# A graph attention and mixture-of-experts kernel: the score pass over runs of 1536 edges, with the source rows added by the gather

## The chip, the cores and the metric

The kernel runs on one core of a Trainium2 chip. The metric is the device time in microseconds of one execution; the median of three runs of the kernel before is 5319.39 us. Five engines work side by side, each with its own instruction stream, and meet through semaphores: TensorE (PE in the profile; PEld is its weight load), VectorE (DVE), ScalarE (ACT), GpSimd (POOL) and SyncE (SP, which only starts DMAs here). DMAs are moved by 16 engines that all queues share.

## What is computed

`x` has 12500 rows of 256 floats; 200000 edges, sorted by target, name a source row and a target row each.

```python
f = layernorm(x)
z = (f @ W_s.T)[src] + (f @ W_t.T)[dst]
z = where(z >= 0, z, 0.2 * z)
e = (z @ W_attn.T)[:, 0]
alpha = softmax of e over all edges with the same src
x = x + segment_sum(f[src] * alpha, dst) @ W_fc.T + b_fc
f = layernorm(x)
x = x + the two best of six experts (256-256-256-256, relu), weighted by a router
```

## The kernel before, in words

Nodes are padded to 12544, which is 98 blocks of 128. There are four stages, each an `nc.Block` that ends when all its engines are done.

*Setup* (L130 to 220) loads weights and finds for each block the edge at which it begins, `window_starts`.

*Projection* (L223 to 353) goes through the blocks in 14 rounds of 7. DVE normalises, PE turns the block (L299) and multiplies it by `w_s` (L308), ACT copies both products out of PSUM (L327, L331), and two DMAs store them: `ft_table` (the turned rows) from SP and `ps_table` (the source projection) from ACT.

*Score pass* (L359 to 694). Each block has one window: 2304 edges from its first one, as 18 slots of 128 edges (a slot is a column `k` of the index tile, one edge per partition). A window has 9 pairs of slots, and pairs `q` run over two windows per loop step. Per slot POOL gathers 128 rows of `ps_table` by an indirect DMA (L444), from an index column `sc_idx`; a ring of 6 pairs of `ps_rows` holds them. PE multiplies the one-hot matrix of the slot's targets with the block's target rows (L493), which puts each edge's target row into PSUM, and for two pairs of three it adds the gathered rows with an identity matmul (L498). For the third pair DVE adds them (L663). ACT takes the sum of each row (L556) and the absolute value (L558 or L552); DVE multiplies by the sign of the attention weights and sums (`dot`, L581). From the plain sum and this one `score` (L614 to 619) makes `e_all`. The target rows come from `block_product` (L472), one matmul over `w_t_fc` per block that gives both the target projection and the features times `W_fc`; ACT keeps it (L540) and stores both.

Beside that runs the sum of the exponentials per source node: DVE splits the source number into high and low part (L591, L592), compares both with `iota` into `hi_hot` (L625) and `lo_hot` (L639), ACT weighs `hi_hot` by the exponentials (L531), and PE adds the products up (L459). DVE also compares the window's targets, which a DMA has spread to all partitions (`sc_dst_row`, L418), with the node number into `one_hot` (L607). POOL's stream in this stage has nothing but gathers, ahead of each pair a wait (`hold`) for the ring. SP loads each window one ahead.

*Verdict and tail* (L697 to 763): the largest and smallest score and the number of edges found decide `fits`, and maxima and sums of the nodes are stored into two more columns of `feat_table`. If `fits` is 0, a slow path over all edges follows; with these inputs it is 1.

*Mixing pass* (L937 to 1583): per window POOL gathers 18 x 128 rows of `feat_table` (L1009), DVE makes the weighted one-hot (`alpha_hot`, L1038) from `e_all`, PE sums (L1047), and in between PE runs router and experts of the blocks before (L1092 to L1245).

## Time and profile before

| | |
|---|---|
| median of 3 runs | 5319.39 us (5317.01 to 5319.52) |
| span of the profiled execution | 5316.0 us |
| PE busy | 4714.1 us, 89% |
| POOL busy | 3651.7 us, 69% |
| DVE busy | 2869.0 us, 54% |
| ACT busy | 2426.9 us, 46% |
| moved by DMA | 693.76 MB, 131 GB/s in the mean |

The span runs from the first to the last instruction; the device time of a run lies some 3.4 us above it. A busy share is a mean over stages that differ, so the rows below are read stage by stage. A busy time on POOL is the time in which it writes the descriptors of a gather, not the time in which the rows move. "Idle before" with a releaser says what ended the wait of an engine; "issue" is a pause for which the trace shows no reason.

### The profile page before, as it was taken

The numbers are of one execution on the slowest core, as the hardware profiler recorded it, in microseconds if no ns is written. First come the engines' busy times: TensorE is split into PE (matmuls) and PEld (weight loads), VectorE is DVE, ScalarE is ACT, GpSimd is POOL, SyncE is SP. The second block draws the span as 40 slices with busy tenths as digits, with TensorE's granted clock in tenths as the row PEclk, the third lists the DMA queues.
The fourth block names the chain that finished last, engine by engine and source line by source line (L and its number), as shares of the span: only waits on it lengthen the run. The fifth ranks groups of instructions, "written<-read, shape, count | busy, mean of one in ns | idle before, by whom it ended". The sixth has DMA issues, their size and how long they took to land. (4 is left out here: it accounts for less than half of the span.)

```text
span 5316.0 us, 86742 instructions
## 1 busy us (share of the span) xinstructions
PE 4714.1 (89%) x21865; PEld 4065.4 (76%) x21865; DVE 2869.0 (54%) x11386; ACT 2426.9 (46%) x7219; POOL 3651.7 (69%) x3540
## 2 busy tenths in 40 slices
PE   6788888888888888888847999999999999999999
PEld 4577777777777777777746888888888888888887
DVE  5466666666666666666643444444454444444443
ACT  3456566556565566555632333333333333333333
POOL 0377777777777777777747766666666667666662
PEclk9899999999999999999978999999999999999999
DMA  6655555555555555555554333333333333333331
GB/s 196 196 154 153 153 154 156 154 155 153 154 154 159 153 152 153 152 154 155 156 106 111 107 105 104 106 106 105 105 106 109 102 105 106 105 106 105 105 106 44
DMA packets 370866, 693.76 MB, mean 131 GB/s; under 512 B 139005, under 2 KB 245265, under 8 KB 358286
## 3 DMA queue, kind: packets, MB, share of 16 engines
q0 software_dynamic: 169376, 464.48, 31.1%
q1 hardware_dynamic: 159118, 190.33, 12.0%
q10 hardware_dynamic: 42336, 38.55, 2.1%
q8 instruction: 13, 0.21, 0.0%
q14 instruction: 23, 0.19, 0.0%
HBM read 628.73 MB, written 64.33 MB: 130 GB/s over the span
## 5 line engine op out<-in xcount | busy, mean ns | idle before, releaser
L444 POOL DMA_INDIRECT ps_rows<-ps_table,sc_idx x1764 | 1971.2, 1117 | 721.7 <-issue 478.6
L1009 POOL DMA_INDIRECT f_rows<-feat_table,mx_idx x1764 | 1676.8, 951 | 838.0 <-issue 509.7
L498 PE MATMUL pt_rows<-ps_rows,ident 128*128 128x256 f32 x2352 | 785.5, 418 | 410.1 <-DMA ps_rows<-ps_table,sc_idx 409.7
L493 PE MATMUL pt_rows<-pt_out_block,one_hot 128*128 128x256 f32 x3528 | 1143.8, 426 | 0.8 <-ACT pt_out_block L540 0.8
L493 PEld LDWEIGHTS pt_rows<-pt_out_block,one_hot 128*128 128x128 f32 x3528 | 920.5, 314 | 38.3 <-issue 2.8
L1047 PE MATMUL agg_bank<-f_rows,alpha_hot 128*128 128x256 f32 x3528 | 862.4, 383 | 89.0 <-DVE alpha_hot L1038 83.4
L1218 ACT ACTIVATE h_t<-layer_bank,eb 128x256 f32<-128x256 f32 x1176 | 486.1, 469 | 860.3 <-PE layer_bank L1210 593.2
L498 PEld LDWEIGHTS pt_rows<-ps_rows,ident 128*128 128x128 f32 x2352 | 478.1, 210 | 499.4 <-DMA ps_rows<-ps_table,sc_idx 458.5
L1047 PEld LDWEIGHTS agg_bank<-f_rows,alpha_hot 128*128 128x128 f32 x3528 | 660.2, 190 | 210.9 <-DVE alpha_hot L1038 107.4
L556 ACT ACTIVATE unused<-pt_rows 128x256 f32<-128x256 f32 x1176 | 440.9, 380 | 654.2 <-PE pt_rows L498 654.1
L663 DVE SCALAR_TENSOR_TENSOR z<-ps_rows,pt_rows 128x256 f32<-128x256 f32 x588 | 224.3, 418 | 901.9 <-PE pt_rows L493 832.8
L581 DVE SCALAR_TENSOR_TENSOR z<-z,w_sign 128x256 f32<-128x256 f32 x1764 | 661.5, 420 | 0.2 <-ACT z L552 0.2
L459 PEld LDWEIGHTS node_sums<-hi_hot,lo_hot 128*128 128x128 f32 x3528 | 527.6, 206 | 78.7 <-issue 50.3
L1210 PE MATMUL layer_bank<-f_t,ew 128*128 128x256 f32 x2352 | 564.7, 383 | 0.9 <-ACT h_t L1218 0.9
L1229 PE MATMUL layer_bank<-h_t,ew 128*128 128x256 f32 x2352 | 555.6, 379 | 0.0
L531 ACT ACTIVATE hi_hot<-hi_hot,weight 128x98 f32<-128x98 f32 x1764 | 532.5, 375 | 0.0
L459 PE MATMUL node_sums<-hi_hot,lo_hot 128*128 128x98 f32 x3528 | 506.8, 284 | 4.6 <-ACT hi_hot L531 4.6
L1210 PEld LDWEIGHTS layer_bank<-f_t,ew 128*128 128x128 f32 x2352 | 438.5, 190 | 73.5 <-issue 15.9
L1229 PEld LDWEIGHTS layer_bank<-h_t,ew 128*128 128x128 f32 x2352 | 442.5, 190 | 60.1 <-ACT h_t L1218 0.3
L1038 DVE TENSOR_SCALAR alpha_hot<-iota,mx_local,alpha 128x128 f32<-128x128 f32 x1764 | 484.7, 362 | 3.5
L558 ACT ACTIVATE z<-pt_rows 128x512 f32<-128x512 f32 x588 | 351.3, 597 | 0.0
L1253 DVE SCALAR_TENSOR_TENSOR mixed<-f_bank,share,mixed 128x256 f32<-128x256 f32 x294 | 128.3, 477 | 372.2 <-PE f_bank L1245 372.2
(155 smaller groups left out, 4557.9 us busy)
## 6 DMA issues: line engine op xcount, KB each, us to landing
sc_dst_row<-in_dst SPq DMA_DIRECT2D x98, 1152.0 KB
ps_rows<-ps_table,sc_idx POOLq DMA_INDIRECT x1764
f_rows<-feat_table,mx_idx POOLq DMA_INDIRECT x1764, 2.8
x_in<-in_x SPq DMA_DIRECT2D x98, 128.0 KB, 2.7
ps_table<-proj ACTq DMA_DIRECT2D x98, 128.0 KB, 2.4
ft_table<-f_t SPq DMA_DIRECT2D x98, 128.0 KB, 2.3
ft_block<-ft_table SPq DMA_DIRECT2D x98, 128.0 KB
pt_table<-pt_out_block ACTq DMA_DIRECT2D x98, 128.0 KB
```

The source lines that it names most:

```text
L444: gp.indirect_dma_start(ps_rows[r][:, j, :], None, ps_table, bass.IndirectOffsetOnAxis(ap=idx[h][:, k:k + 1], axis=0)).then_inc(gathered[r ...
L459: last = pe.matmul(node_sums[:, 0:blocks], lo_hot[h][:, k, :], hi_hot[h][:, k, :], start=ends and b == 0 and k == 0, stop=ends and b == bl ...
L493: last = pe.matmul(pt_rows[r][:, j * D:(j + 1) * D], one_hot[h][:, k::SLOTS], pt_out_block[h][:, 0:D], start=True, stop=not on_pe)
L498: last = pe.matmul(pt_rows[r][:, j * D:(j + 1) * D], ident[:, :], ps_rows[q % pair_ring][:, j, :], start=False, stop=True)
L531: last = act.activation(hi_hot[h][:, k, :], hi_hot[h][:, k, :], ACT.Copy, scale=weight[h][:, k:k + 1])
L581: last = dve.scalar_tensor_tensor(z[r][:, j, :], z[r][:, j, :], (1 - NEG_SLOPE) / 2, w_sign[:, :], ALU.mult, ALU.mult, accum_out=e_all[:, ...
L1009: gp.indirect_dma_start(f_rows[h][:, k, :], None, feat, bass.IndirectOffsetOnAxis(ap=idx[h][:, k:k + 1], axis=0)).then_inc(gathered[h], 16)
L1038: last = dve.tensor_scalar(alpha_hot[h][:, k, :], iota[:, :], local[h][:, k:k + 1], alpha[h][:, k:k + 1], ALU.is_equal, ALU.mult)
L1047: last = pe.matmul(agg_bank[h][:, 0:D], alpha_hot[h][:, k, :], f_rows[h][:, k, 0:D], start=k == 0, stop=k == SLOTS - 1)
L1210: last = pe.matmul(layer_bank[0][:, half * D:(half + 1) * D], ew1[:, e * KD + k, half * P:(half + 1) * P], f1_t[:, k, :], start=k == 0, st ...
L1218: last = act.activation(to[:, half, :], layer_bank[layer][:, half * D:(half + 1) * D], ACT.Relu, bias=bias[:, e * KD + half:e * KD + half ...
L1229: last = pe.matmul(layer_bank[1][:, half * D:(half + 1) * D], ew2[:, e * KD + k, half * P:(half + 1) * P], h1_t[e % 2][:, k, :], start=k = ...
```

## The change

The score pass no longer goes by windows of a block. The edges are cut into 132 runs ("stretches") of 1536, the last ones padded, of 12 slots each, two stretches to a span of 24 slots: 66 spans, 33 loop steps. A stretch takes its targets from the 128 nodes that begin with its first edge's target; their numbers (`bases`) are read in setup, stored and read back by SP, which loads the 128 target rows from `pt_table`.

- Projection computes both parts, source and target (`w_st`, two banks), with two more columns each (258 instead of 256), and stores three tables: `ft_table`, `ps_table`, `pt_table`. The weights are multiplied by the absolute attention weights; the two columns carry 0.2 times the plain sum and its negative, so that one `max(z, 0)` times `w_sign`, summed, is the score.
- Per slot PE makes one product of one-hot and target rows (258 columns). ACT copies it into a ring of 12 `z` tiles. POOL's gather adds the source rows to the `z` tile (`compute_op=ALU.add`); it waits for ACT's copy once per two slots. DVE makes one `scalar_tensor_tensor` with an accumulator per slot.
- The identity matmul, the sums and absolute values on ACT and the adds on DVE are gone. The features times `W_fc` are three products of 256 columns per step (`block_features`).
- On DVE all `tensor_scalar` and copies inside the loop become `tensor_tensor` or `scalar_tensor_tensor`, with a column spread as second input.
- Scores are stored to `e_flat` span by span, and the mixing pass loads each window's scores as a third load beside sources and targets. Experts' weights are loaded early in the score pass instead of at its end.
- `fits` also asks that no block has more than 2304 edges, for which setup reads the starts back.

```diff
# projection: PE, ACT, SP
-                            last = pe.matmul(product[l % banks][:, 0:D], f_t[l][:, k, :], w_s[:, k, :], start=k == 0, stop=k == KD - 1)
+                            for part in range(2):
+                                last = pe.matmul(product[l % product_banks][part][:, 0:FW], f_t[l][:, k, :], w_st[:, k, part, :],
+                                                 start=k == 0, stop=k == KD - 1)
...
-                        act.activation(proj[l][:, :], product[l % banks][:, 0:D], ACT.Copy).then_inc(proj_ok, 1)
+                        for part in range(2):
+                            last = act.activation(proj[l][:, part, :], product[l % product_banks][part][:, 0:FW], ACT.Copy)
+                        last.then_inc(proj_ok, 1)
...
+                            sp.wait_ge(proj_ok, r * lanes + l + 1)
+                            sp.dma_start(rows_of(pt_table, r, l), proj[l][:, 1, :]).then_inc(proj_stored[l], 16)
...
# score pass, POOL
+                        for q in range(STEP_SLOTS):
+                            h, r, n = q // SPAN_SLOTS, q % ring, STEP_SLOTS * g + q
+                            if q % SPAN_SLOTS == 0:
+                                hold(gp, idx_in[h], 16 * (g + 1))
+                            if q % 2 == 0:
+                                hold(gp, z_ok, n + 2)
+                            k = q % SPAN_SLOTS
+                            gp.indirect_dma_start(z[r][:, :], None, ps_table,
+                                                  bass.IndirectOffsetOnAxis(ap=idx[h][:, k:k + 1], axis=0),
+                                                  compute_op=ALU.add).then_inc(gathered[r // 2], 16)
...
# PE
+                            if not first or q >= z_ring:
+                                pe.wait_ge(z_ok, n - z_ring + 1)
+                            pe.matmul(pt_rows[r][:, 0:FW], one_hot[h][:, part * STRETCH + k:(part + 1) * STRETCH:TILES],
+                                      pt_block[h][:, part, :], start=True, stop=True).then_inc(pt_ok, 1)
...
# ACT
+                            act.wait_ge(pt_ok, n + 1)
+                            if not first or q >= ring:
+                                act.wait_ge(dot_ok, n - ring + 1)
+                            act.activation(z[r][:, :], pt_rows[q % z_ring][:, 0:FW], ACT.Copy).then_inc(z_ok, 1)
...
# DVE
+                    def dot(g, q, r):
+                        if q % 2 == 0:
+                            dve.wait_ge(gathered[r // 2], 32 * (STEP_SLOTS // ring * g + q // ring + 1))
+                        dve.scalar_tensor_tensor(z[r][:, :], z[r][:, :], 0.0, w_sign[:, :],
+                                                 ALU.max, ALU.mult, accum_out=e_all[:, bass.ds(STEP_SLOTS * g + q, 1)]).then_inc(dot_ok, 1)
...
-                        dve.tensor_scalar(one_hot[h][:, cols], dst_row[h][:, cols], node_id[:, bass.ds(2 * g + h, 1)], None,
-                                          ALU.is_equal).then_inc(one_hot_ok, 1)
+                        dve.tensor_tensor(one_hot[h][:, some], dst_row[h][:, some],
+                                          node_of[:, bass.ds(PARTS * (2 * g + h) + part, 1)].to_broadcast([P, STRETCH]),
+                                          ALU.is_equal).then_inc(one_hot_ok, 1)
...
# SP
+                        hold(sp, score_ok, b + 1)
+                        sp.dma_start(span_of(e_flat, b), e_all[:, bass.ds(b * SPAN_SLOTS, SPAN_SLOTS)].rearrange("p (j k) -> p j k", j=PARTS)).then_inc(e_stored, 16)
...
# mixing pass
-                load_window(sp, start, idx[h][:, :], dst_cols[h][:, :], loaded[h])
+                load_window(sp, start, ((idx[h][:, :], a["src"]), (dst_cols[h][:, :], a["dst"]), (e_cols[h][:, :], e_flat)), loaded[h])
```

In a span the order on DVE is: scores of the span before at slot 1, `hi_hot` at slot 2, thirds of `lo_hot` at slots 4, 7 and 10, the opening of the next span at slot 14, its two one-hot compares at slots 16 and 20, and a dot at each slot.

## Rows read from the trace of the kernel before

**Rows 1.** Stages: length, then busy us (count) per engine, clock, DMA, GB/s.

```profile
37.00:193.00 156.00, 129.34 (x586) 93.98 (x584) 81.66 (x303) 68.48 (x209) 0.00 (x0) 1.00 0.74 240
...
204.60:2712.90 2508.30, 2097.01 (x9711) 1843.89 (x9710) 1569.44 (x6343) 1492.55 (x5162) 1971.19 (x1764) 0.93 0.51 154
2712.90:2775.60 62.70, 15.03 (x100) 14.23 (x98) 21.47 (x44) 9.73 (x36) 0.04 (x1) 0.65 0.64 85
...
2850.00:5316.00 2466.00, 2448.59 (x11390) 2093.67 (x11388) 1161.52 (x4578) 847.02 (x1802) 1620.38 (x1705) 1.00 0.37 102
```

**Rows 2.** The page's groups: count, busy us, mean ns, idle us before.

```profile
L444 POOL DMA_INDIRECT ps_rows<-ps_table,sc_idx x1764 | 1971.2, 1117 | 721.7 <-issue 478.6
L1009 POOL DMA_INDIRECT f_rows<-feat_table,mx_idx x1764 | 1676.8, 951 | 838.0 <-issue 509.7
L498 PE MATMUL pt_rows<-ps_rows,ident 128*128 128x256 f32 x2352 | 785.5, 418 | 410.1 <-DMA ps_rows<-ps_table,sc_idx 409.7
```

**Rows 3.** POOL's waits, 204 to 2713 us: total us, times, longest.

```profile
POOL ps_rows L444 <- issue: 478.6, 1571, 0.3
POOL ps_rows L444 <- DMA ft_block<-ft_table: 199.2, 49, 184.5
```

**Rows 4.** POOL in order of time, score pass: start us, us.

```profile
1499.22 0.94 POOL L444 DMA_INDIRECT ps_rows<-ps_table,sc_idx  x1 [0.30 <-issue]
...
1507.98 1.25 POOL L444 DMA_INDIRECT ps_rows<-ps_table,sc_idx  x1 [0.30 <-issue]
...
1511.21 1.12 POOL L444 DMA_INDIRECT ps_rows<-ps_table,sc_idx  x1 [0.30 <-issue]
...
1516.38 1.14 POOL L444 DMA_INDIRECT ps_rows<-ps_table,sc_idx  x1 [0.30 <-issue]
...
1521.58 2.38 POOL L444 DMA_INDIRECT ps_rows<-ps_table,sc_idx  x1 [0.30 <-issue]
```

**Rows 5.** DVE in the same stretch.

```profile
1507.47 0.95 DVE L639 TENSOR_TENSOR lo_hot<-src_pos,iota 128x768 f32<-128x768 f32 x1
...
1511.05 0.42 DVE L581 SCALAR_TENSOR_TENSOR z<-z,w_sign 128x256 f32<-128x256 f32 x1
...
1511.39 0.82 DVE L607 TENSOR_SCALAR one_hot<-sc_dst_row,node_id 128x1152 f32<-128x1152 int32 x1
...
1516.29 0.42 DVE L581 SCALAR_TENSOR_TENSOR z<-z,w_sign 128x256 f32<-128x256 f32 x1
...
1521.16 1.99 DVE L625 TENSOR_TENSOR hi_hot<-src_pos,iota 128x1764 f32<-128x1764 f32 x1
```

**Rows 6.** DMA, 500 to 2500 us: packets, MB, share; the gather's issues.

```profile
q0 software_dynamic: 67300, 183.86, 32.0%
q1 hardware_dynamic: 44928, 103.69, 16.3%
q10 hardware_dynamic: 22464, 20.46, 2.9%
...
ps_rows<-ps_table,sc_idx POOLq DMA_INDIRECT x1403
```

**Rows 7.** The projection in order of time, one block, ACT and PE.

```profile
109.55 0.38 ACT L327 ACTIVATE f_t<-turned 128x256 f32<-128x256 f32 x1 [0.68 <-ACT proj L331]
...
109.98 1.13 PE L308 MATMUL product<-w_s,f_t 128*128 128x256 f32 x4
...
110.88 0.38 ACT L327 ACTIVATE f_t<-turned 128x256 f32<-128x256 f32 x1 [0.68 <-ACT proj L331]
```

**Rows 8.** End of the score pass in order of time, ACT and PE.

```profile
2721.81 4.92 ACT L531 ACTIVATE hi_hot<-hi_hot,weight 128x98 f32<-128x98 f32 x18
...
2726.87 4.23 PE L459 MATMUL node_sums<-hi_hot,lo_hot 128*128 128x98 f32 x36 [2.72 <-ACT hi_hot L531]
```

**Rows 9.** Mixing pass: POOL's wait for loads, and one load's issue.

```profile
POOL f_rows L1009 <- DMA mx_dst<-in_dst: 252.8, 48, 6.3
...
2773.10 0.37 SPq L83 DMA_DIRECT2D mx_dst<-in_dst  x1
```

More of the change, by code:

```diff
@@ L50, in gat_moe @@
     groups = blocks // 2
-    windows = blocks * SLOTS
+    spans = -(-n_edges // SPAN)
+    stretches = spans * PARTS
+    cols = spans * SPAN_SLOTS
+    all_windows = -(-n_edges // WIN)
+    assert spans % 2 == 0 and all_windows * SLOTS <= cols and all_windows * WIN <= spans * SPAN
     x_g = a["x"].rearrange("(g h p) c -> g p h c", h=2, p=P)
@@ L510, in _ @@
-                    block_product(0, 0)
+                                block_features(g, FEAT_AT.index(q), first)
+                            pair = q % SPAN_SLOTS // 2
+                            if not first and q % 2 and pair >= HOT_FROM:
+                                at = (pair - HOT_FROM) * HOT_SLOTS
+                                add_exps(2 * g + h - 2, h, range(at, at + HOT_SLOTS))
                     step(0, True)
                     step(1, False)
-                    with pe.Fori(2, groups - 1) as g:
+                    with pe.Fori(2, steps - 1) as g:
@@ L514, in _ @@
                         step(g, False)
-                    step(groups - 1, False, False)
+                    step(steps - 1, False)
                     for h in range(2):
-                        add_exps(blocks - 2 + h, h, range(SLOTS))
+                        add_exps(spans - 2 + h, h, range(SPAN_SLOTS))
                 @block.scalar
@@ new lines, in open_span @@
+                        if not first:
+                            dve.wait_ge(lo_hot_ok, 3 * (b - 1))
+                        for part, op in ((0, ALU.logical_shift_right), (1, ALU.bitwise_and)):
+                            dve.tensor_tensor(src_part[h][:, part, :], idx[h][:, :], shifts[:, part:part + 1].to_broadcast([P, SPAN_SLOTS]),
+                                              op).then_inc(part_ok, 1)
+                        dve.wait_ge(open_ok, 3 * b + 1)
+                        dve.scalar_tensor_tensor(at_least[h][:, :], local[h][:, :], 0.0, ones[:, 0:SPAN_SLOTS],
+                                                 ALU.is_ge, ALU.mult).then_inc(open_ok, 1)
@@ new lines, in step @@
+                        for q in range(STEP_SLOTS):
+                            h, k, b = q // SPAN_SLOTS, q % SPAN_SLOTS, 2 * g + q // SPAN_SLOTS - 1
+                            if more or h == 0:
+                                if k == OPEN_AT:
+                                    open_span(g + h, 1 - h, first and h == 0)
+                                if k in PART_AT:
+                                    one_hot_part(g + h, 1 - h, PART_AT.index(k))
+                            dot(g, q, q % ring)
+                            if first and h == 0:
+                                continue
+                            if k == SCORE_AT:
@@ L674, in step @@
                                     first_maximum()
[L675 removed]
+                            if k == HI_AT:
                                 hi_rows(b, 1 - h, first or (isinstance(g, int) and g == 1 and h == 0))
                                 less(b, 1 - h)
[L678 to L682 removed]
+                            if k in LO_AT:
+                                lo_rows(1 - h, LO_AT.index(k))
+                    open_span(0, 0, True)
+                    for part in range(PARTS):
+                        one_hot_part(0, 0, part)
                     step(0, True)
                     step(1, False)
[L685 removed]
+                    with dve.Fori(2, steps - 1) as g:
                         step(g, False)
[L687 to L692 removed]
+                    step(steps - 1, False, False)
+                    score(spans - 1, 1)
+                    hi_rows(spans - 1, 1, False)
+                    less(spans - 1, 1)
                     for third in range(3):
                         lo_rows(1, third)
[L697 removed]
+            masked = lo_hot[0][:, :, :].rearrange("p k n -> p (k n)")[:, 0:cols]
+            gaps = hi_hot[0][:, :, :].rearrange("p k n -> p (k n)")[:, 0:cols]
             extreme = at_least[0]
```

532 lines of the change are left out of this document (257 added, 275 removed).

## The prediction, before the change was run

> **What bounds the kernel now.** I read the stages first [rows 1]: one row is a stretch of the execution, and what matters in it is how many of its microseconds each engine was busy. The score pass, from the first gather of `ps_rows` to the end of the last, takes 2508.3 us, nearly half of the span. TensorE (PE) has the most busy time there, 2097.01 us, and invites the thought that it is the bound. The costliest groups [rows 2] and what GpSimd (POOL) waited for [rows 3] say otherwise. POOL is busy 1971.2 us with 1764 gathers of 1117 ns, and between two gathers it pauses 0.30 us, whatever the trace names as releaser; of its 199.2 us of waiting for DMA, 184.5 is the one wait ahead of the first gather, and the 48 others share 14.7 us, 0.31 each, the same pause. So POOL never waits for work: 2508.3 / 1764 = 1.422 us per gather is the pass. PE's own big wait is for those gathers: 409.7 us at L498 [rows 2].
>
> What is in these 1.422 us? In order of time [rows 4], an undisturbed gather takes 0.94 or 0.95 us, with the 0.30 pause a period of 1.25. Others take 1.12, 1.14, 1.25, even 2.38. VectorE (DVE) beside them [rows 5] explains each: a gather needs something about 0.14 us after its start, and if DVE is then inside an instruction with two SBUF inputs, the gather stands until that ends and needs 0.81 us more. The `hi_hot` compare ends at 1521.16 + 1.99 = 1523.15, and the gather of 1521.58 ends at 1523.96. The `lo_hot` compare ends at 1508.42, the gather of 1507.98 at 1509.23. The dot product L581 of 1516.29 ends at 1516.71, the gather of 1516.38 at 1517.52. The one-hot compare L607, which has one SBUF tensor and a column of scalars, does not do it: it runs from 1511.39 to 1512.21, and the gather of 1511.21 still ends at 1512.33, held only by the dot that ends at 1511.47. In the mean this standing costs 1.117 - 0.95 = 0.167 us per gather, 3.0 per window of 18.
>
> The mixing pass is PE's: 2448.59 us of 2466 [rows 1].
>
> **Part 1, fewer gathers.** 98 windows of 18 become 66 spans of 24: 1584 gathers instead of 1764. At an unchanged 1.422 us that is 180 x 1.422 = 256 us less.
>
> **Part 2, DVE beside the gathers.** Its long instructions get longer and one kind changes sides. `hi_hot` goes from 18 x 98 to 24 x 98 columns: 1.99 x 24/18 = 2.6 us. A third of `lo_hot` goes from 768 to 1024 columns: 0.95 becomes 1.22. The one-hot compare becomes a `tensor_tensor` over 1536 columns with two SBUF inputs; by the rate of `lo_hot` and `hi_hot` (about 1.04 us per 1000 columns, plus 0.15) 1.75 us, twice per span. An instruction of length d, met at random by a gather every T, costs d x d / 2T while it is shorter than T, and d - T/2 when longer. That gives 1.99 - 0.71 = 1.28 for today's `hi_hot` and 0.32 for each `lo_hot`, 2.2 per window; the 0.8 left of 3.0 are dots, 0.04 each. With T = 1.5: `hi_hot` 1.85, three `lo_hot` 1.5, two one-hots 2.0, 24 dots 1.0, together 6.35 us per span or 0.26 per gather, up from 0.17. T = 0.95 + 0.30 + 0.26 = 1.51. I keep 1.45 to 1.58 as ends, since the meetings fall into phases that this average does not see.
>
> The Trainium skill (SBUF — State Buffer, § Who interferes with whom) has `tensor_scalar` able to enter a two-port mode that blocks GpSimd, and a two-input DVE instruction contend with GpSimd's reads. The second half is what the rows show; the first half would make the new form of the one-hot a saving, and the row of 1511.39 speaks against that.
>
> **Part 3, the gather that adds.** No row shows one. From below, it does what the gather does now, 128 rows of one index column; rows of 1032 bytes cost the same as rows of 1024 (951 ns at L1009, where DVE disturbs less [rows 2]), and I see no reason for less than that. From above, POOL's 0.81 us after the held point is all descriptor writing and doubles: 2.32 us per gather. I take the lower end, because it is the nearest row for the same index count, and keep the upper for the rivals. On the DMA engines the gather queue takes 32.0% of 16 engines in 2000 us for 1403 gathers [rows 6], 7.3 engine-us each; if reading the target too doubles it, 14.6. The other queues take 16.3% and 2.9%, 79 engine-us per window (1403 / 18 = 78 windows), at most 105 per span, 4.4 per gather. 
>
> **Part 4, work that goes away beside the bound.** The identity matmul (785.5 us of PE, L498 [rows 2]), the two ACT passes and DVE's adds go; ACT gets one copy per slot. PE, ACT and DVE were covered by POOL and stay so; all this pays nothing directly. POOL now waits for ACT's copy (`z_ok`) with 12 slots in hand, some 18 us against a loop of landing, dot and copy of a few us: nothing, unless gathers land later than 12 us after their issue; behind a late `z_ok` stand all later gathers, for whose rows DVE's dots wait, and behind the dots DVE's compares for the next span, for which PE waits. SP stores scores and loads two `pt_block`s; behind its wait for the scores stand only loads a span ahead.
>
> Part 1 to 4: 1584 x 1.51 = 2392 us, 116 less.
>
> **Part 5, projection.** It takes 156 us now for 98 blocks, 1.59 each [rows 1], paced by ACT's chain, f_t copies 1.33 us apart [rows 7], with a bubble per round of seven. After it PE makes eight passes instead of four (source and target rows), at the mixing pass's rate (11390 instructions in 2448.59 us, 0.215 [rows 1]) 1.72 us, up to 0.25 each by the 1.13 us of four [rows 7]; with the transposes' 0.3 that is 2.0 to 2.3 per block, more than ACT's 1.33 + 0.28 for a second copy. With 0.2 of bubble 2.25 x 98 = 220 us: +64. If ACT paced, +27; at 2.3 and with the third store of 129 KB in the way, +90.
>
> **Part 6, ends.** Setup: `bases` and the start row go out and come back before the block ends, about 4 us more. Score start: the first gather must now wait for the one-hot (1.75), a matmul and ACT's copy, which the old first gather did not, and for a larger `dst_row`: +6. Score tail: ACT weighs 24 instead of 18 columns (18 take 4.92) and PE adds 48 instead of 36 products (4.23) after the last dot [rows 8]: +1.6 and +1.4, with small savings +3. Mixing: a third load of 9 KB ahead of POOL's wait. POOL waits there up to 6.3 us in 48 of 98 windows, 252.8 us in all [rows 9], while PE is full, so I cost it at +1; without that cover one more issue of 0.37 us [rows 9] per window would be 36 us.
>
> Sum: -116 + 64 + 4 + 6 + 3 + 1 = -38. Against the span of 5316.0 that is 5278; the runs' median lies 3.4 us above the span, so **5281 us**. With T from 1.45 to 1.58 and projection from +27 to +90, this case spans 5150 to 5420 at its corners, mostly 5190 to 5370.
>
> **Rivals.**
> 1. *The adding gather costs POOL more.* The place is L444's successor, the price 1584 us per us of gather. The sum above turns at +38 / 1584 = 0.024 us per gather: beyond that the change is a loss. Half of the upper end, +0.4, gives 5281 + 634 = 5915; +0.1 gives 5440; the full 0.81 some 6560. For it: an add needs a second source. Against: part of the 0.81 us is not per row.
> 2. *The DMA engines become the bound.* If an added row takes three times a copied one, (21.9 + 4.4) / 16 = 1.64 us per gather, 2600 us and 5490. For it: the burst of `dst_row` already starves PE. Against: two thirds of the engines' time is free of gathers now.
> 3. *The standing falls instead of rising.* If gathers start just as DVE is idle, because DVE now waits for the same landings, the standing is 0.15 and T = 1.40: 2218 us and 5107. For it: DVE has less to do per slot. Against: the long compares are met whatever the phase.
> 4. *It is a wash.* T = 1.534 cancels everything else. The slimmer PE, ACT and DVE then show in the rows and not in the time.
>
> **How the numbers follow.** The forecast case (the add is free for POOL, T 1.45 to 1.58) gets 0.60; about two thirds of it lies below 5306. Rival 1 gets 0.25, rival 2 0.06, rival 3 0.09; rival 4 lies within the forecast case. Faster by over 0.2% (about what a measurement of this kernel can tell from no change, 11 us): 0.42 + 0.09 = 0.51. Within 0.2%: 0.10. Slower: 0.08 from the forecast case, 0.31 from rivals 1 and 2, together 0.39. The range goes from 5170, which leaves out most of rival 3, to 5650, which takes in rival 2 and the small prices of rival 1 and leaves out an add that costs over 0.23 us. The likeliest case's own range is 5190 to 5370.
>
> **What would show it.** In the profile after, the gather group has 1584 rows; its shortest ones tell part 3: 0.95 us as now, or more. Its mean should be 1.20 us with pauses of 0.30; pauses above that mean POOL waits for `z_ok`, rival 2's sign, as is a DMA share near 1. Gathers of 2.5 us or more should stand beside `hi_hot`, and gathers of 1.5 beside the one-hots. The projection should last 220 us with PE never waiting for ACT. The mixing pass should keep its 2466 us. The forecast is wrong if the shortest gather is over 1.0 us.

## The result, and the profile after

The changed kernel takes 6504.0 us (6500.6 to 6507.6) where the kernel before takes 5319.0: a ratio of 1.2226, interval 1.221 to 1.2241. It is slower by 1185 us, where 38 us less had been forecast, and it lies far above the range's end of 5650. Its profiled execution has a span of 6498.8 us, 1182.8 more than before's 5316.0.

First the stages, by windows of the execution (length, then busy us and count of PE, PEld, DVE, ACT and POOL, granted clock, DMA share, GB/s), to be read against [rows 1]:

```profile
37.00:264.00 227.00, 201.52 (x980) 166.71 (x980) 83.73 (x318) 103.04 (x308) 0.00 (x0) 1.00 0.73 222
284.26:3891.23 3606.97, 1607.13 (x6677) 1480.95 (x6675) 1295.46 (x4141) 996.23 (x3306) 2622.27 (x1584) 0.70 0.59 100
...
4031.00:6497.00 2466.00, 2451.91 (x11383) 2095.29 (x11381) 1158.49 (x4575) 845.82 (x1802) 1623.54 (x1703) 1.00 0.38 103
```

The second line is the score pass, from the first gather of `z` to the end of the last. It took 2508.3 us before and takes 3607.0 now. PE, DVE and ACT are each busy for less than half of it; POOL is busy for 2622 of it, though it has fewer gathers. The projection is 71 us longer, the mixing pass keeps its 2466 us. In one table, beside the forecast and beside an experiment that comes below (the changed kernel without the add and without POOL's wait):

| us against before | forecast | after | without add and wait |
|---|---|---|---|
| first gather starts later (setup, projection, start) | +74 | +79.7 | +80.8 |
| score pass | -116 | +1098.7 | -97.7 |
| from the last gather to the end | +4 | +4.4 | +6.7 |
| span | -38 | +1182.8 | -10.2 |

All of the miss is in the score pass. Its groups on the page (count, busy us, mean ns, idle us before and its main releaser), which answer to [rows 2]:

```profile
L519 POOL DMA_INDIRECT z<-ps_table,sc_idx x1584 | 2622.3, 1655 | 1247.9 <-ACT z L621 847.4
L568 PE MATMUL pt_rows<-pt_block,one_hot 128*128 128x258 f32 x3168 | 1212.7, 525 | 1990.4 <-ACT z L621 1197.9
L1046 POOL DMA_INDIRECT f_rows<-feat_table,mx_idx x1764 | 1682.3, 954 | 831.9 <-issue 507.9
...
L592 ACT ACTIVATE weight<-weight 128x24 f32<-128x24 f32 x66 | 14.7, 223 | 1482.1 <-DVE weight L699 1482.1
```

The gather of the score pass takes 1655 ns in the mean, before 1117; that of the mixing pass, which does not add, is at 954 as good as unchanged (951). And POOL now waits for ACT's copies: of the 847.4 us, 263.2 are ahead of the first gather, 584 lie inside the pass, and the pauses of 0.30 that the trace happens to put down to ACT are among them. Taken over all pauses of the pass, the time above 0.31 us each is 501.9 us. In order of time (start us, us, idle before):

```profile
2036.01 1.54 POOL L519 DMA_INDIRECT z<-ps_table,sc_idx  x1 [0.30 <-issue]
2037.86 1.54 POOL L519 DMA_INDIRECT z<-ps_table,sc_idx  x1 [0.30 <-issue]
2039.70 1.54 POOL L519 DMA_INDIRECT z<-ps_table,sc_idx  x1 [0.30 <-issue]
2041.55 1.54 POOL L519 DMA_INDIRECT z<-ps_table,sc_idx  x1 [0.30 <-issue]
2043.39 1.54 POOL L519 DMA_INDIRECT z<-ps_table,sc_idx  x1 [0.30 <-issue]
2052.88 1.87 POOL L519 DMA_INDIRECT z<-ps_table,sc_idx  x1 [7.95 <-ACT z L621]
```

Two things stand here against [rows 4]. An undisturbed gather takes 1.54 us and not 0.946, with the same pause of 0.30: 0.594 us more for each of 1584, 941 us. And once per span, always at its slot 6, POOL waits some 8 us. This happens in 65 of the 66 spans (the first has no exponentials before it), 7.7 us above the usual pause in the mean: 502 us, or 0.317 us per gather. Per gather the balance is then: +0.594 for the shortest, +0.317 for the waits, and -0.056 because gathers now stand less beside DVE (1.655 - 1.540 = 0.115, before 0.171). That makes 1.422 + 0.855 = 2.277, and 1584 x 2.277 = 3607.

What POOL waits for at slot 6 is in the same stretch of the other engines:

```profile
2039.45 0.38 SPq L493 DMA_DIRECT2D sc_dst_row<-in_dst  x1
...
2048.39 0.43 DVE L644 SCALAR_TENSOR_TENSOR z<-z,w_sign 128x258 f32<-128x258 f32 x1 [7.22 <-DMA z<-ps_table,sc_idx]
2048.75 2.60 DVE L690 TENSOR_TENSOR hi_hot<-src_part,iota 128x2352 f32<-128x2352 int32 x1
2051.27 0.23 DVE L699 SCALAR_TENSOR_TENSOR weight<-e_all,taken_off,limits 128x24 f32<-128x24 f32 x1
...
2051.54 0.22 ACT L592 ACTIVATE weight<-weight 128x24 f32<-128x24 f32 x1 [22.69 <-DVE weight L699]
2051.70 0.66 ACT L621 ACTIVATE z<-pt_rows 128x258 f32<-128x258 f32 x2
```

ACT's stream has the exponentials of the span before (L592) at slot 6, and the copies for slot 7 and later stand behind them. The exponentials wait for `weight` from DVE (L699), which DVE makes after the dot of slot 2, behind `hi_hot`; and the dot of slot 2 waits until the gathers of slots 2 and 3 have landed. So POOL's gather of slot 6, which needs the copies of slots 6 and 7, cannot start before the landing of slot 3, although the ring has 12 tiles. From the end of that gather's issue (2039.70 + 1.54 = 2041.24) to the start of slot 6 (2052.88) are 11.64 us; the gathers of slots 4 and 5 with their pauses fill 3.69 of them, and 7.95 are left. In the 11.64 the landing has the largest part, 7.15 us. Counted from its start that gather lands after 8.69 us, where the median from issue to landing is 3.9: SP has just issued the loads for the next span, 1.5 MB of them `sc_dst_row`.

My theory from this: two costs, the add in the gather, paid on POOL (0.594 us each), and ACT's order, which turns a landing delayed by the burst into a wait of POOL. The rivals: that the gather is long because of something else in the new layout, and that the burst of loads alone makes the wait.

### The profile page after: what moved, and what is told of

Same layout as the page of the kernel before. It is cut to its first block and busy times, and to the rows that moved or that the text cites. A ratio compares the mean times of both kernels' runs of the same rounds, so it can differ in the third digit from the quotient of the medians.

```text
span 6498.8 us, 77493 instructions
## 1 busy us (share of the span) xinstructions
PE 4301.0 (66%) x19187; PEld 3777.2 (58%) x19187; DVE 2596.9 (40%) x9192; ACT 1961.9 (30%) x5455; POOL 4309.2 (66%) x3366
## 3 DMA queue, kind: packets, MB, share of 16 engines
q0 software_dynamic: 312800, 442.50, 38.6%
## 5 line engine op out<-in xcount | busy, mean ns | idle before, releaser
L519 POOL DMA_INDIRECT z<-ps_table,sc_idx x1584 | 2622.3, 1655 | 1247.9 <-ACT z L621 847.4
L568 PE MATMUL pt_rows<-pt_block,one_hot 128*128 128x258 f32 x3168 | 1212.7, 525 | 1990.4 <-ACT z L621 1197.9
L568 PEld LDWEIGHTS pt_rows<-pt_block,one_hot 128*128 128x128 f32 x3168 | 977.5, 363 | 2079.7 <-ACT z L621 1222.5
L644 DVE SCALAR_TENSOR_TENSOR z<-z,w_sign 128x258 f32<-128x258 f32 x1584 | 625.4, 426 | 2301.7 <-DMA z<-ps_table,sc_idx 2301.7
L621 ACT ACTIVATE z<-pt_rows 128x258 f32<-128x258 f32 x1584 | 576.3, 387 | 1154.3 <-PE pt_rows L568 735.8
L600 ACT ACTIVATE hi_hot<-hi_hot,weight 128x98 f32<-128x98 f32 x1584 | 477.6, 374 | 0.0
L592 ACT ACTIVATE weight<-weight 128x24 f32<-128x24 f32 x66 | 14.7, 223 | 1482.1 <-DVE weight L699 1482.1
L1282 PE MATMUL layer_bank<-ew,h_t 128*128 128x256 f32 x1176 | 277.7, 379 | 0.0
L1282 PE MATMUL f_bank<-ew,h_t 128*128 128x256 f32 x1176 | 277.7, 379 | 0.0
L1290 DVE SCALAR_TENSOR_TENSOR mixed<-layer_bank,share,mixed 128x256 f32<-128x256 f32 x294 | 128.7, 479 | 321.9 <-PE layer_bank L1282 321.8
```

Of the source, the lines that this page charges most:

```text
L519: gp.indirect_dma_start(z[r][:, :], None, ps_table, bass.IndirectOffsetOnAxis(ap=idx[h][:, k:k + 1], axis=0), compute_op=ALU.add).then_inc ...
L568: pe.matmul(pt_rows[r][:, 0:FW], one_hot[h][:, part * STRETCH + k:(part + 1) * STRETCH:TILES], pt_block[h][:, part, :], start=True, stop=T ...
L621: act.activation(z[r][:, :], pt_rows[q % z_ring][:, 0:FW], ACT.Copy).then_inc(z_ok, 1)
L644: dve.scalar_tensor_tensor(z[r][:, :], z[r][:, :], 0.0, w_sign[:, :], ALU.max, ALU.mult, accum_out=e_all[:, bass.ds(STEP_SLOTS * g + q, 1) ...
L1282: last = pe.matmul(down_bank(e)[:, h * D:(h + 1) * D], h2_t[e % 2][:, k, h * P:(h + 1) * P], ew3[:, e * KD + k, :], start=k == 0, stop=k = ...
```

## Experiments: the two costs

**Without the add.** The gather overwrites `z`, all else is as in the changed kernel; the target rows are then missing from the scores.

```diff
-                                                  bass.IndirectOffsetOnAxis(ap=idx[h][:, k:k + 1], axis=0),
-                                                  compute_op=ALU.add).then_inc(gathered[r // 2], 16)
+                                                  bass.IndirectOffsetOnAxis(ap=idx[h][:, k:k + 1], axis=0)).then_inc(gathered[r // 2], 16)
```

> The changed kernel, its gather without the add: it overwrites the target rows, so they are missing from the scores. Theory: the 0.594 us by which the shortest gather grew (0.946 to 1.540) is the price of the add on POOL and nothing else. Then the shortest gather is 0.95 again, and 1584 x 0.594 = 941 us go: 5563 us, somewhat more if the standing beside DVE rises again with the shorter period (at most to the predicted 0.26 per gather, +230), and the wait of some 7.6 us at slot 6 of each span stays. Rival: the gather is long because of what else is new around it (rows of 1032 bytes, rings of 12 single tiles, a wait at every second gather); then it stays at 1.5 us and the time near 6504.

Measured: 5488 us, 1.0305 times before (1.0265 to 1.0346). The group on its page:

```profile
L519 POOL DMA_INDIRECT z<-ps_table,sc_idx x1584 | 1792.7, 1132 | 1063.1 <-ACT z L620 686.0
```

Two of its gathers, the second behind the wait at slot 6:

```profile
2026.13 0.95 POOL L519 DMA_INDIRECT z<-ps_table,sc_idx  x1 [0.30 <-issue]
2032.01 0.94 POOL L519 DMA_INDIRECT z<-ps_table,sc_idx  x1 [4.92 <-ACT z L620]
```

The undisturbed gather is back at 0.946 us: the price is the add's, and neither the 1032 bytes of a row nor the new ring causes it. The mean of 1.132 holds 0.186 of standing. The wait at slot 6 stays in 65 spans, but it is shorter than had been expected, 4.85 us above the pause, since the dot of slot 2 starts earlier: 4.1 us after the start of the gather of slot 3, in the changed kernel 8.7 (medians of the spans). The sum comes out: 6504 - 941 - 65 x 2.9 + 1584 x (0.186 - 0.115) = 5487.

**Exponentials later.** ACT's exponentials go from slot 6 to slot 13, the weighing from 3 rows in each of 8 pairs to 4 rows in each of 6.

```diff
-        HOT_FROM, HOT_SLOTS = 4, 3
+        HOT_FROM, HOT_SLOTS = 6, 4
...
-                                if q % SPAN_SLOTS == 6:
+                                if q % SPAN_SLOTS == 13:
```

> The changed kernel with ACT's exponentials and weighing moved from slot 6 (weighing 3 rows at each of 8 pairs) to slot 13 (4 rows at each of 6 pairs). Theory: the wait of 7.6 us that POOL has once per span at slot 6 comes from ACT's order: its copy for slot 7 stands behind the exponentials, which wait for DVE's work of slot 2. Moved to slot 13 nothing of ACT stands in the way, POOL's ring of 12 gives it the lead it needs, the waits shrink to a fifth or less, and 400 to 500 us go: about 6040 us. Rival: the wait is made by the burst of the next span's loads (DMA share 1.00 for 12 us), which delays landings whatever ACT does; then the wait stays, at this or another slot, and the time is above 6400.

Measured: 6084 us, 1.1424 times before (1.1391 to 1.1457). POOL's waits (us in total, times, longest):

```profile
POOL z L519 <- issue: 380.9, 1250, 0.3
POOL z L519 <- ACT z L621: 365.8, 334, 263.6
```

263.6 us are the wait ahead of the first gather; the 102.2 left are 333 pauses of 0.31. The wait is gone, with the burst of loads still in place, so ACT's order was needed for it. The gain is 420 and not 502 us because the standing rises from 0.115 to 0.164 per gather: `hi_hot` used to fall into POOL's wait, where it held nobody; now a gather stands beside it in 65 spans.

**Without the burst.** Exponentials at slot 6 as in the changed kernel, but from the third span on only 64 columns of the target numbers are loaded, and the one-hots compare old numbers.

```diff
-                            sp.dma_start(dst_row[h][:, :], a["dst"][bass.ds(b * SPAN, SPAN)].partition_broadcast(P)).then_inc(loaded[h], 16)
+                            sp.dma_start(dst_row[h][:, :] if first else dst_row[h][:, 0:64],
+                                         a["dst"][bass.ds(b * SPAN, SPAN if first else 64)].partition_broadcast(P)).then_inc(loaded[h], 16)
```

> The changed kernel, exponentials at slot 6 as there, but from the third span on only 64 of the 1536 columns of the target indices are loaded, so the 1.5 MB load per span is gone (the one-hots compare old numbers). Theory: the wait of 7.7 us per span is made by ACT's order alone and stays, 6 to 7.7 us, shorter only by what the burst delays a landing: 6380 to 6504. Rival: the burst makes it; then the wait falls under 2 us, and 66 x 6 = 400 us go: about 6100.

Measured: 6268 us, between the two expectations. One of the 65 waits:

```profile
2033.20 1.54 POOL L520 DMA_INDIRECT z<-ps_table,sc_idx  x1 [0.30 <-issue]
2038.89 1.87 POOL L520 DMA_INDIRECT z<-ps_table,sc_idx  x1 [4.15 <-ACT z L622]
```

The waits are 4.07 us above the pause in the median, with the burst 7.7. The dot of slot 2 starts 5.1 us after the start of the gather of slot 3, with the burst 8.7. So I had put too much on ACT's order alone: about half of each wait is there without the burst, and the other 3.6 us, 236 us of the kernel, are the delay of the landing by the burst. The burst's half reaches POOL only through the order, as the run before shows.

**Both edits.** Gather without the add, exponentials at slot 13: the diffs of those two experiments together, so the target rows are again missing from the scores.

> Both edits together: the gather without the add (target rows missing from the scores) and ACT's exponentials at slot 13. This is the case that the forecast described: 0.95 us per gather and no wait for ACT's copies. If its other terms were right the score pass takes 1584 x 1.51 = 2392 us and the whole 5281; if the standing beside DVE is nearer to the 0.115 us seen in the changed kernel, 1.37 per gather and about 5060. Rival: another wait ends last once these two are gone (the loads' burst, DVE's dots); then the pauses between gathers stay above 0.30 us and the time is above 5400.

Measured: 5314 us, 0.9984 times before (0.9973 to 0.9996). This is the kernel that the forecast had described. The gather's group on its page, then its score pass as a window (columns as above):

```profile
L519 POOL DMA_INDIRECT z<-ps_table,sc_idx x1584 | 1925.6, 1216 | 749.2 <-issue 386.9
```

```profile
285.42:2695.97 2410.55, 1572.03 (x6676) 1455.26 (x6675) 1287.66 (x4134) 1022.86 (x3305) 1925.64 (x1584) 0.79 0.53 149
```

The standing is 1.216 - 0.946 = 0.270, forecast 0.26; the period 2410.55 / 1584 = 1.522, forecast 1.51. With the two costs out, the longer projection and the longer standing eat up nearly all that the fewer gathers give: 10 us are left, and not the 38 that were forecast. By the table above, the other 28 are 18 in the score pass, 7 ahead of it and 3 behind it.

**The add alone, in the kernel before.** Its gather adds into tiles that are zeroed once; the source rows are scaled by 0.001.

```diff
+                                                      compute_op=ALU.add).then_inc(gathered[r], 16)
+                    for r in range(pair_ring):
+                        gp.memset(ps_rows[r][:, :, :], 0.0).then_inc(ps_zeroed, 1)
...
+                        act.activation(proj[l][:, :], product[l % banks][:, 0:D], ACT.Copy, scale=0.001).then_inc(proj_ok, 1)
```

> The kernel before with one thing of the change: its gather adds into its tile instead of overwriting it. The tiles are zeroed once and the source rows scaled by 0.001, so sums of many rows stand in place of one row. Theory: the price belongs to the add, 0.594 us for each of 1764 gathers: shortest gather 1.54, +1048 us less some standing, 6370 (6250 to 6400), with the score pass at 3500 us and POOL's pauses still at 0.30. Rival: the price belongs to the new layout; then the gather stays at 0.95 and the time within 30 us of 5319.

Measured: 6280 us, 1.1792 times before (1.1758 to 1.1827). An undisturbed gather:

```profile
1500.05 1.54 POOL L445 DMA_INDIRECT ps_rows<-ps_table,sc_idx  x1 [0.30 <-issue]
```

It takes 1.54 us here too, pauses stay at 0.30, and the pass grows by 959 us, or 0.544 for each of 1764 gathers, since the standing falls to 0.121. The price goes with the add and with nothing else of the change.

## Experiments: what the add's price hangs on

Two kernels take the exponentials at slot 13 and let every second gather overwrite, so that both prices stand side by side. In one a gather moves half of the columns, in the other half of the rows.

```diff
-                            gp.indirect_dma_start(z[r][:, :], None, ps_table,
+                            gp.indirect_dma_start(z[r][:, 0:FW // 2], None, ps_table.rearrange("n (t c) -> (n t) c", t=2),
...
-                                                  compute_op=ALU.add).then_inc(gathered[r // 2], 16)
+                                                  **({} if q % 2 else {"compute_op": ALU.add})).then_inc(gathered[r // 2], 16)
```

> The changed kernel with the later exponentials, and gathers that move 129 columns of a row instead of 258; every second one overwrites instead of adding (so the scores hold parts of rows only). Theory, the add's 0.594 us is descriptor work of POOL, so much per row: half as wide, the adding gathers still take 1.54 us and the overwriting ones 0.946. Rival, it goes with the bytes: then adding gathers take about 0.95 + 0.30 = 1.24 us. The mean period is then half of 1.84 and half of 1.25, some 1.55 and the standing; the time about 5500 (theory) or 5250 (rival).

```diff
-                            gp.indirect_dma_start(z[r][:, :], None, ps_table,
-                                                  bass.IndirectOffsetOnAxis(ap=idx[h][:, k:k + 1], axis=0),
+                            gp.indirect_dma_start(z[r][0:P // 2, :], None, ps_table,
+                                                  bass.IndirectOffsetOnAxis(ap=idx[h][0:P // 2, k:k + 1], axis=0),
```

> As the run with half the columns, but with whole rows and 64 instead of 128 of them; every second gather overwrites. It splits each price into a fixed part and a part per row. Theory, the add's price is per row and there is no fixed part to it: the adding gathers of 64 rows are longer than the overwriting ones by half of 0.594, 0.30 us. Rival, the add has a fixed price of a gather: still 0.59 us longer. If the 0.81 us of work behind the point where a gather is held were all per row, the overwriting gather would take 0.14 + 0.40 = 0.54 us.

Measured: 5698 us with half the columns, 5557 with half the rows, one run of each, so the argument goes by the gathers and not by these times. The 5698 lie above the 5500 that the theory had given: the mean gather is 1466 ns, 0.21 us above the middle of its two kinds, and so much standing had not been allowed for. First two gathers with half the columns, then two with half the rows, each time the adding one first:

```profile
1504.14 1.54 POOL L519 DMA_INDIRECT z<-ps_table,sc_idx  x1 [0.30 <-ACT z L621]
1505.98 0.98 POOL L519 DMA_INDIRECT z<-ps_table,sc_idx  x1 [0.31 <-issue]
```

```profile
1499.68 1.40 POOL L519 DMA_INDIRECT z<-ps_table,sc_idx  x1 [0.31 <-ACT z L621]
1501.39 0.93 POOL L519 DMA_INDIRECT z<-ps_table,sc_idx  x1 [0.30 <-issue]
```

Bytes hardly matter to POOL: at half the width the adding gather still takes 1.54 us, the plain one 0.98. Rows matter more to the add than to the plain gather. With 64 rows the adding gather takes 1.402 and the overwriting one 0.926, so the add costs 0.476 instead of 0.594, where the theory of a price per row had asked for 0.30. If the price goes up evenly with the rows, these four numbers make about 0.36 us of the add's price fixed for a gather and 0.24 the part of its 128 rows; of the plain gather only 0.04 goes with the rows. What POOL does in the fixed part, no view shows.

The price lies behind the point at which DVE holds a gather. In the changed kernel, one of DVE's compares and the gather beside it:

```profile
2005.09 1.22 DVE L704 TENSOR_TENSOR lo_hot<-src_part,iota 128x1024 f32<-128x1024 int32 x1
...
2005.68 2.05 POOL L519 DMA_INDIRECT z<-ps_table,sc_idx  x1 [0.30 <-issue]
```

The compare ends at 2006.31 and the gather at 2007.73, 1.42 us later, where a plain gather needs 0.81.

## Experiments: the standing beside DVE, and a version that is faster

**One-hot by scalars.** The run of both edits with the one-hot compare in its old form.

```diff
-                        dve.tensor_tensor(one_hot[h][:, some], dst_row[h][:, some],
-                                          node_of[:, bass.ds(PARTS * (2 * g + h) + part, 1)].to_broadcast([P, STRETCH]),
-                                          ALU.is_equal).then_inc(one_hot_ok, 1)
+                        dve.tensor_scalar(one_hot[h][:, some], dst_row[h][:, some],
+                                          node_of[:, bass.ds(PARTS * (2 * g + h) + part, 1)], None,
+                                          ALU.is_equal).then_inc(one_hot_ok, 1)
```

> The run of both edits (gather without the add, exponentials at slot 13), with the one-hot compare as it was before: one SBUF tensor and a column of scalars instead of two SBUF tensors. Theory: a compare with two SBUF inputs holds a gather and this form does not. In the run of both edits the gathers of slots 18 and 22, beside the two compares, take 1.95 and 2.37 us, and those after them 1.15 and 0.97: together 2.6 us more than 0.95 each. They go to 0.95 to 1.1, 66 x 2.4 = 158 us less: 5156 (5140 to 5200). Rival: the form of the compare does not matter to POOL, or the new form blocks it as well; then 5300 to 5314 stays.

Measured: 5216 us, 0.9799 times before (0.9765 to 0.9833), 99 us less than with both edits and not 158. DVE's compare and the gather beside it:

```profile
1541.41 1.02 DVE L673 TENSOR_SCALAR one_hot<-sc_dst_row,node_of 128x1536 f32<-128x1536 int32 x1
...
1541.57 1.68 POOL L519 DMA_INDIRECT z<-ps_table,sc_idx  x1 [0.30 <-issue]
```

The compare ends at 1542.43, the gather 0.82 us after it: it was held, by an instruction with one SBUF tensor. The form is cheaper because it is shorter (1.02 us instead of 1.75), not because it lets gathers pass. The trace of before shows the same for five gathers, all in its first 307 us, a place that I had not read:

```profile
304.08 0.82 DVE L607 TENSOR_SCALAR one_hot<-sc_dst_row,node_id 128x1152 f32<-128x1152 int32 x1
304.18 1.53 POOL L444 DMA_INDIRECT ps_rows<-ps_table,sc_idx  x1 [0.30 <-issue]
```

304.90 + 0.81 = 305.71, the gather's end. In [rows 4, 5] the gather of 1511.21 was already standing beside a dot when the one-hot came; by the times it got its turn at the dot's end, ahead of the one-hot.

The Trainium skill (SBUF — State Buffer, § Who interferes with whom) counts `tensor_scalar` among the instructions that can take the port pair shared with GpSimd and lock it out until they end. This case agrees, with the 1.68 us above; the prediction had held one row against it.

**Counts in PSUM.** The run of both edits, and the row of counts that `hi_hot` and `lo_hot` compare with lies in PSUM (with four instead of six PSUM tiles for the target rows).

```diff
-                                          iota[:, 0:blocks].unsqueeze(1).to_broadcast([P, SPAN_SLOTS, blocks]),
+                                          iota_bank[:, 0:blocks].unsqueeze(1).to_broadcast([P, SPAN_SLOTS, blocks]),
```

> The run of both edits (gather without the add, so the target rows are missing from the scores; exponentials at slot 13), with the row of counts that the compares hi_hot and lo_hot read moved from SBUF to PSUM (and four instead of six PSUM tiles for the target rows, to make room). Theory: an instruction of DVE holds a gather by its two SBUF inputs; with one of them in PSUM the gathers beside hi_hot and lo_hot (slots 6, 7, 10, 11, 12, 13 and 14 of the run of both edits, 2.9 us over 0.95 each) come down to 0.95 as far as the dots leave them, and 66 x 2.5 = 165 us go: 5150 (5110 to 5200). Rival: what holds a gather is a long instruction of DVE, wherever its inputs lie; then 5300 to 5330 stays.

Measured: 5100 us, 0.9579 times before (0.956 to 0.9598). DVE's `hi_hot`, and POOL beside it:

```profile
1525.80 2.60 DVE L691 TENSOR_TENSOR hi_hot<-src_part,iota_bank 128x2352 f32<-128x2352 int32 x1
...
1526.03 0.94 POOL L521 DMA_INDIRECT z<-ps_table,sc_idx  x1 [0.30 <-issue]
1527.28 0.95 POOL L521 DMA_INDIRECT z<-ps_table,sc_idx  x1 [0.30 <-issue]
```

The compare is as long as before, 2.60 us, and two gathers pass beside it undisturbed. In the kernel before such a gather stood to its end [rows 4, 5]. So with these compares it is the second input from SBUF that holds a gather, and 214 us hung on it. That is more than the 165 that had been expected, and 5100 lies below the expected range: in the run of both edits the gathers beside `hi_hot` and `lo_hot` stood for 3.5 us per span (each gather's time above 0.946 us, put down to the DVE instruction that runs 0.14 us after its start), not for 2.5.

**The sum in PSUM.** A version that keeps spans and projection. The gather overwrites tiles of its own; for every second pair PE adds them in PSUM by the identity matmul, two slots behind, and DVE's dot reads PSUM; for the others DVE adds and then sums. ACT no longer copies the target rows, so its exponentials can stay at slot 6; POOL waits for the dots of 12 slots before, and the one-hot is the one by scalars. The scores are whole again.

```diff
-                            if q % 2 == 0:
-                                hold(gp, z_ok, n + 2)
+                            if q % 2 == 0 and (not first or q >= ring):
+                                hold(gp, dot_ok, n + 2 - ring)
...
+                            pe.matmul(pt_rows[q % z_ring][:, 0:FW], ident[:, :], ps_rows[q % ring][:, :],
+                                      start=False, stop=True).then_inc(full_ok, 1)
...
+                                dve.tensor_tensor(z[q % 8 + j][:, :], pt_rows[(q + j) % z_ring][:, 0:FW], ps_rows[(q + j) % ring][:, :],
+                                                  ALU.add).then_inc(sum_ok, 1)
```

> A version that keeps the spans and the projection of the change and takes its two costs out: the gather overwrites tiles of its own; half of the pairs are added to the target rows in PSUM by an identity matmul, half by DVE from PSUM, so ACT copies nothing and POOL waits for dots only, 12 slots behind; the one-hot is the compare with a column of scalars. Theory: POOL is the bound again, 0.95 + 0.30 and a standing of 0.15 to 0.25 per gather (dots from PSUM hold nothing, or as before): 1584 x 1.40 to 1.50, 2220 to 2380 us, and with 2892 around it 5110 to 5270. Rival: PE is the bound, with an identity matmul on half of the slots and the clock below 1.0; then POOL's pauses are over 0.35 and the time is 5300 or more.

Measured: 5157 us, 0.9688 times before (0.9672 to 0.9704), with pauses of 0.305 and a standing of 0.179: POOL is the bound.

**The sum in PSUM, counts and signs too.** The same with the counts in PSUM, and the signs `w_sign` in PSUM for the dots whose `z` is in SBUF (again with four PSUM tiles for the target rows).

```diff
-                        dve.scalar_tensor_tensor(z[q % 8][:, :], z[q % 8][:, :] if adds_on_dve(q) else pt_rows[q % z_ring][:, 0:FW], 0.0, w_sign[:, :],
+                        dve.scalar_tensor_tensor(z[q % 8][:, :], z[q % 8][:, :] if adds_on_dve(q) else pt_rows[q % z_ring][:, 0:FW], 0.0,
+                                                 iota_bank[:, P:P + FW] if adds_on_dve(q) else w_sign[:, :],
```

> The version before this, with the row of counts and the signs of the weights in PSUM too, so that only the one-hot compares and small instructions of DVE read SBUF alone. Theory: two SBUF inputs hold a gather and nothing else of DVE does except the one-hot; the standing falls to 0.03 to 0.10 and the pass to 1584 x 1.28 to 1.36, 2030 to 2150 us: 4920 to 5050. Rival: with POOL out of the way PE or DVE becomes the bound near 1.4 per slot; then the pauses between gathers are over 0.35 us and the time is that of the version before, 5110 to 5270.

Measured: 4958 us, 0.9311 times before (0.9296 to 0.9327). The gather's group on its page, then the score pass as a window:

```profile
L535 POOL DMA_INDIRECT ps_rows<-ps_table,sc_idx x1584 | 1546.8, 977 | 765.5 <-issue 421.3
```

```profile
272.54:2333.24 2060.70, 1884.36 (x8180) 1685.12 (x8181) 1474.02 (x4922) 484.02 (x1724) 1546.80 (x1584) 0.93 0.63 176
```

The gather's mean is 977 ns, so of 0.171 us of standing 0.031 are left; the mean pause is 0.325 instead of 0.305, so POOL begins to wait now and then; its longest wait for a dot is 2.1 us. PE, busy for 1884 of 2061 us, is the busiest engine; that it is the next bound is not shown. Against before, the first gather starts 67.9 us later, the pass is 447.6 shorter, and the end 21 longer.

## Why the prediction was wrong

**Part 3 failed, and with it most of the sum.** It took the lower end of the adding gather's cost, that of the plain one, "the nearest row for the same index count". The gather costs 1.54 instead of 0.946 us. Both ends had been named and the turn at 0.024 us per gather worked out; that is a thirty-fourth of the 0.81 between the ends, and the chance of 0.60 for the lower end had no row behind it. The nearness of the row was in the number of indices, while what was unknown was the add. The upper end was built wrongly too: it doubled 0.81 us as descriptor work, and the half-row run shows that only some 0.04 of a plain gather goes with its rows. That the price landed between the ends (0.594 of 0 to 0.81) is rival 1, which had a chance of 0.25; at its price of 1584 us per us it would have said 5281 + 941 = 6222, and the run with only the wait taken away shows 6084.

The Trainium skill (Collectives: The Full Stack, § The bandwidth ceiling) has the add of a reduce-scatter in the DMA path read two sources, with two read descriptors per chunk. Of after, the gather queue over the whole span, and in the window from 500 to 2500 us with its issues (packets, MB, share of 16 engines; count, median us to landing):

```profile
q0 software_dynamic: 312800, 442.50, 38.6%
```

```profile
q0 software_dynamic: 125580, 115.25, 45.3%
...
z<-ps_table,sc_idx POOLq DMA_INDIRECT x873, 3.9
```

The trace agrees that the queue has more to do, but not in the factor of two: 312800 less the 1764 x 48 of the mixing pass are 144 packets per gather, where there were 48, three times as many; and 45.3% of 16 x 2000 us for 873 gathers are 16.6 engine-us, against 7.3 before and an estimate of 14.6. That the DMA engines would not be the bound was right, their share is 0.59.

**Part 4 failed as well: "nothing, unless gathers land later than 12 us after their issue".** The 12 slots of the ring were counted, but not what else stands in ACT's stream ahead of a copy. With the exponentials at slot 6, POOL could go only two gathers (slots 4 and 5) beyond the one whose landing DVE waited for; about half of the wait is there without the burst, and the burst's later landings add the rest. It cost 502 us in the changed kernel, 425 of them net. The text had asked who waits behind a late `z_ok`, but not what ACT itself waits for between two of them.

**Part 1 held, and Part 2 in its sum, in part by luck.** With the two costs out, the period is 1.522 (forecast 1.51) and the standing 0.270 (0.26). By the instruction that gathers stood beside, the trace of both edits has per span 1.9 us at `hi_hot` (forecast 1.85), 1.6 at `lo_hot` (1.5), 2.6 at the one-hots (2.0) and 0.35 at the dots (1.0): the last two misses cancel. In the changed kernel itself the standing was only 0.115: `hi_hot` fell into POOL's wait, where no gather stood beside it, and the longer period is likely to have done the rest. Rival 3 named that fall, but not its reason. One reading inside Part 2 was wrong and did no harm to the sum, since the changed kernel does not use that form: that the one-hot by scalars holds no gather.

**Part 5 and Part 6 held.** Setup +3.5 (first matmul at 39.73 us instead of 36.19; forecast +4), projection and score start +76 (forecast +70), end +4.4 (+4), mixing pass 2466 us as before. One sign of Part 5 did not come: PE was never to wait for ACT in the projection, and its products did so 13 times, 22.0 us in all.

By its own tests the forecast said when it would be wrong: a shortest gather over 1.0 us, and pauses above 0.30. Both came. It had put the second down to POOL's wait for `z_ok` with the DMA engines as the bound, though; the wait was for `z_ok`, but through ACT's order, with the burst behind it.

## What to carry to other kernels

When an operation that no row shows is repeated some 1500 times on the engine that is the bound, its price is the whole forecast: measure it alone first, or give the case that it costs something most of the chance. A ring's slack is not its number of tiles but what is left of it after each wait that stands in the same engine's stream ahead of the release; follow the stream of the engine that signals, not only the one that waits. And beside indirect gathers, look first at which inputs DVE's long instructions read: moving one constant row to PSUM gave 214 us here, nearly what a tenth fewer gathers were to give (256).

## What the hardware showed that was not expected

- An indirect gather that adds costs POOL 1.54 us against 0.946, 1.54 against 0.98 at half the width of a row, and 1.40 against 0.93 with 64 rows. When it has been held by DVE it needs 1.42 us from the end of DVE's instruction, a plain one 0.81: all of the add's price lies behind that point.
- A `tensor_scalar` with one SBUF tensor holds a gather as a compare with two SBUF inputs does; a compare with one input in SBUF and one in PSUM does not, at the same duration of 2.60 us.
- The loads for a span delayed the landing of a 132 KB gather that was under way from about 4 us to 8.7, counted from its start to the start of the dot that waits for it; without the largest of these loads, 1.5 MB spread over all partitions, it was 5.1.
- PE's granted clock in the score pass fell from 0.93 to 0.70 of its upper level (2.4 GHz) in the mean, with pauses of PE up to 20.6 us; the same product of one-hot and target rows took 525 ns against 492 in the fastest version. With PE busy for 1607 of 3607 us no wait of POOL is seen to hang on that: its long pauses are those at slot 6.
